# First batch re-ordered: one engine subtracts, loads and the down products change places

## The chip, the cores and the metric

The kernel runs on one core of a Trainium2 chip. The metric is device time in microseconds for one execution: 318.92 (median of three runs, 318.77 to 319.38).

## The reference, cut to what matters

There are B = 8 batches of a 256 x 256 matrix x. Each batch has a step number (1 to 98) and an expert label (0 to 2), both read from tables in memory.

```
h   = x + T[step-1] @ x                              # 256 x 256
ffn(h, wi0, wi1, wo) = (gelu(h@wi0) * (h@wi1)) @ wo   # inner width 1024
e = ffn(h, Wi0[label], Wi1[label], Wo[label]);  s = ffn(h, sWi0, sWi1, sWo)
w = softmax(relu([e[row 0], s[row 0]] @ g0) @ g1)     # two numbers per batch
out = h + w[0]*e + w[1]*s
```

## The kernel before

Every product is of fp32 numbers split in two parts: HI (ScalarE copies the number into the fp32r type) and LO (a subtraction, number minus HI). TensorE then makes three passes, HI*HI, HI*LO and LO*HI. So every tensor that TensorE reads is first copied by ScalarE and then subtracted, by VectorE or by GpSimd.

**Weights.** A net's weights come in six pieces of 512 KB: k = 0, 1 (the left halves of Wi0 and Wi1), 2, 3 (the right halves), 4, 5 (the halves of Wo). Piece (n, k) is piece k of net n: n = 0 is the shared net, kept for all batches, and n = b + 1 is the expert of batch b. There is one landing buffer raw[k] for each k, so piece (n+1, k) is loaded only when the subtraction of (n, k) is done (`piece_split[k]`, line 254). The shared pieces 0 and 1 come as two quarters each (`load_first`), each 256 KB.

**A batch.** TensorE runs eight up tiles (`up_tile`, line 629): tiles 0 to 3 of the shared net, 4 to 7 of the expert. Each is 12 matmuls into up_gate and 12 into up_lin. ScalarE takes the gelu of up_gate, VectorE multiplies by up_lin (line 532), ScalarE and VectorE split the product (lines 405, 519). Tile t waits for the multiplication of tile t-2. Then 96 matmuls (`down_chunk`, line 648) make two row chunks c of two nets: c0 shared, c0 expert, c1 shared, c1 expert. The signal `down_ready[0]` follows the second of these. It releases the gate: ScalarE copies a row (line 434), GpSimd spreads it over the partitions, VectorE reduces it (line 550 and on), GpSimd sums, VectorE and ScalarE form the softmax.

**The next batch's h.** After tile 6 TensorE makes the next h (`h_product`, line 621). VectorE adds x and transposes it in blocks (lines 501, 493), SyncE's DMAs write it to memory and read it back turned (lines 272, 277), ScalarE makes its HI part (line 391, behind the gate row's copy) and VectorE its LO part (line 505, behind the gate's small operations up to line 560). The next batch's tile 0 waits for that LO part.

**The start and the first batch.** SyncE issues the tables, the identity, x, and, after it has waited for the step table, T of batch 0 in two halves, the quarters of the shared Wi, (0,2), (0,3), the next T (eight DMAs), the next x, then (1,0), (1,1), (0,4), (0,5), (1,2), (1,3), g0, g1, (1,4), (1,5). TensorE meanwhile multiplies the identity by itself (`stay_warm`: `FILL[0]` times before T is turned by `turn_T0`, `FILL[1]` times behind it), then makes hT directly (`hT_product`), then the rows of h (`product_rows`), then the tiles. In the first batch GpSimd makes nine of the LO parts: the two quarters of piece (0,1) and the seven pieces of `POOL_PIECES`; VectorE makes the others.

**What sets the order.** Each engine runs its own written list; `pieces_before` says before which tile ScalarE and VectorE take which piece. TURN_T and SPLIT_T say after which tile the next T is turned and split.

Of the kernel before, what the change touches and what calls it, by code (L numbers as in the profile page):

```python
# [13 lines left out]
def conditioned_residual_kernel(nc, x, itok_t, itok_e, T, Wi0, Wi1, Wo, sWi0, sWi1, sWo, g0, g1, out):  # L14
# [25 lines left out]
    FILL = (5, 3, 3)  # L40
# [4 lines left out]
    TURN_T, SPLIT_T = {"first": 0, "middle": 2}, {"first": 2, "middle": 4}  # L45
    H_TILE = 6
    POOL_PIECES = ((0, 3), (1, 1), (0, 4), (0, 5), (1, 3), (1, 4), (1, 5))
# [6 lines left out]
    with ExitStack() as ctx:  # L54
# [71 lines left out]
        ones_made, ident_landed, library_loaded = sem("ones_made"), sem("ident_landed"), sem("library_loaded")  # L126
        first_landed = [sem(f"first{m}_landed") for m in range(2)]
# [95 lines left out]
        def _(sp):  # L223
            sp.dma_start(steps_sb[:, :], itok_t.rearrange("(o b) -> o b", o=1)).then_inc(steps_landed, 16)
            sp.dma_start(ident, eye).then_inc(ident_landed, 16)
            sp.dma_start(x_sb[:, :, :], x[0:1, :, :].rearrange("o (c p) d -> p (o c) d", p=P)).then_inc(x_landed, 16)
            sp.dma_start(labels_sb[:, :], itok_e.rearrange("(o b) -> o b", o=1)).then_inc(labels_landed, 16)

            def load_x(b):
                wait(sp, h_done, b)  # L230
                if is_first(b - 1):
                    sp.wait_ge(x_lo_done, 1)
                sp.dma_start(x_sb[:, :, :], x[bass.ds(b, 1), :, :].rearrange("o (c p) d -> p (o c) d", p=P)
                             ).then_inc(x_landed, 16)
# [48 lines left out]
            def load_first(q):  # L283

                for m, src in enumerate((sWi0, sWi1)):
                    sp.dma_start(quarter(raw_view(m), q),  # L286
                                 src[:, q * HALF // 2:(q + 1) * HALF // 2].rearrange("(c p) n -> p c n", p=P)
                                 ).then_inc((first_landed, raw_landed)[q][m], 16)
# [9 lines left out]
            sp.wait_ge(labels_landed, 16)  # L298
            label = expert_of(0)
            for k in WI_HALF0:  # L300
                load_piece(1, k, label)
            for k in WO:
                load_piece(0, k)
            for k in WI_HALF1:
                load_piece(1, k, label)
# [32 lines left out]
        @block.gpsimd  # L338
        def _(pool):
            nc.gpsimd.memset(ones[:, :], 1.0).then_inc(ones_made, 1)  # L340
            pool.wait_ge(ones_made, 1)
            nc.gpsimd.partition_all_reduce(lmax[:, :], ones[:, :], P, bass.bass_isa.ReduceOp.add
                                           ).then_inc(library_loaded, 1)


            def first_lo(q):
                pool.wait_ge((first_hi_done, hi_done)[q][1], 1)
                nc.gpsimd.tensor_tensor(quarter(piece_dst(True, 1, LO), q), quarter(raw_view(1), q),
                                        quarter(piece_dst(True, 1, HI), q).bitcast(FP32), ALU.subtract
                                        ).then_inc((first_split, piece_split)[q][1], 1)  # L350

            first_lo(0)
            first_lo(1)
# [18 lines left out]
        def _(act):  # L372
# [8 lines left out]

            def keep_h(b):

                act.wait_ge(h_done, b + 1)
                wait(act, final_done[SC - 1], b)
                nc.scalar.copy(h_keep[:, :, :], h_sb[:, :, :]).then_inc(h_kept, 1)
# [21 lines left out]
            def batch(kind, b):  # L408
                sets = pieces_before(kind, b)
                for t in range(TILES):  # L410
                    for n, k in sets.get(t, ()):
                        piece_hi(n, k)
                    act.wait_ge(gate_ready, TILES * b + t + 1)
                    wait(act, prod_lo_done, TILES * b + t - 1)
                    nc.scalar.activation(prod[:, t % 2], up_gate[t % 2][:, :, :], ACT.Gelu_apprx_tanh  # L415
                                         ).then_inc(gelu_done, 1)
                    if t > 0:
                        prod_hi(b, t - 1)
                    if t == 1:
                        keep_h(b)  # L420
                    if t == SPLIT_T.get(kind):
# [31 lines left out]
            x_hi(0)  # L453
            for r in range(SC):
                act.wait_ge(of_half(r, tT_ready), 1)
                nc.scalar.copy(rows0(tT_split, HI, r), turned_rows0(r)).then_inc(of_half(r, tT_hi_done), 1)
            first_hi(0, 0)
            first_hi(0, 1)
            for kc in range(DC):
                act.wait_ge(of_half(kc, hT_ready), 1)  # L460
                nc.scalar.copy(hT_split[:, HI, kc, :], hT0_rows(kc)).then_inc(of_half(kc, hT_hi_done), 1)
            first_hi(1, 0)
# [5 lines left out]
        def _(dve):  # L468
# [20 lines left out]
            def turn_h(b):  # L489
                dve.wait_ge(h_done, b + 1)  # L490
# [17 lines left out]
            def piece_lo(n, k):  # L508
                if isinstance(n, int) and (n, k) in POOL_PIECES:
                    return  # L510
# [11 lines left out]
            def batch(kind, b):  # L522
                sets = pieces_before(kind, b)
                for t in range(TILES):
                    for n, k in sets.get(t, ()):
                        piece_lo(n, k)
                    if t == H_TILE + 1 and kind != "last":
# [14 lines left out]
                for n, k in sets.get(TILES, ()):  # L542
                    piece_lo(n, k)
                if kind == "first":
                    dve.wait_ge(g0T_done, DC)
# [41 lines left out]

            x_lo(0)
            for r in range(SC):
# [3 lines left out]
            def first_lo(q):  # L593
                dve.wait_ge((first_hi_done, hi_done)[q][0], 1)
                nc.vector.tensor_tensor(quarter(piece_dst(True, 0, LO), q), quarter(raw_view(0), q),
                                        f32(quarter(piece_dst(True, 0, HI), q)), ALU.subtract
                                        ).then_inc((first_split, piece_split)[q][0], 1)

            first_lo(0)
# [4 lines left out]
            first_lo(1)  # L604
            for r in range(SC):
                dve.wait_ge(of_half(r, h_ready), 1)
                nc.vector.tensor_copy(h_sb[:, r], h_rows0[r][:, 0, :]).then_inc(of_half(r, h_done), 1)
# [4 lines left out]
        def _(pe):  # L612
# [35 lines left out]
            def down_chunk(c, net):  # L648
# [3 lines left out]
                for i, (f, l, r) in enumerate(terms):  # L652
                    last = nc.tensor.matmul(down[c][:, col, :], prod_split[:, net, l, f, c * P:(c + 1) * P],  # L653
# [3 lines left out]
            def batch(kind, b):  # L657
                pe.wait_ge(hT_lo_done, b + 1)
                for t in range(TILES):
                    up_tile(kind, b, t)  # L660
                    if t == H_TILE - 1 and kind == "first":
                        turn_g0()
                    if t == H_TILE and kind != "last":
                        h_product(b + 1)

                if kind == "first":
                    for k in WO:
                        pe.wait_ge(piece_split[k], 1)
# [3 lines left out]
                down_chunk(0, SHARED)  # L672
                pe.wait_ge(prod_lo_done, TILES * (b + 1))
                for k in WO:
                    pe.wait_ge(piece_split[k], b + 2)
# [5 lines left out]
            def stay_warm(n):  # L681

                for _ in range(n):
                    nc.tensor.matmul(up_lin[1][:, 0, 0:P], ident, ident, start=True, stop=True)
# [24 lines left out]

            pe.wait_ge(ident_landed, 16)  # L710
            stay_warm(FILL[0])
# [9 lines left out]
            for r in range(SC):  # L721
                product_rows(h_rows0[r][:, 0, :], r).then_inc(of_half(r, h_ready), 1)
# [25 lines left out]
```

## Time and profile before

| | |
|---|---|
| time, median of three runs | 318.92 us |
| profiled execution: time / span | 319.14 / 317.0 us |
| TensorE busy | 299.5 us of the span, 94% |
| VectorE, ScalarE, GpSimd busy | 209.6, 171.0, 33.2 us |
| mean granted TensorE clock | 0.984 |
| DMA | 39.02 MB, mean 123 GB/s |

Busy time of TensorE is the time in which some matmul is in flight. A time in the trace counts from the first instruction. The span leaves out what lies around it, 2.1 us here. A source line that is reached through a helper stands for all its callers, so the tile's name tells which one it is.

### The profile page before, as it was taken

The numbers are of one execution on the slowest core, as the hardware profiler recorded it, in microseconds if no ns is written. First come the engines' busy times: TensorE is split into PE (matmuls) and PEld (weight loads), VectorE is DVE, ScalarE is ACT, GpSimd is POOL, SyncE is SP. The second block draws the span as 40 slices with busy tenths as digits, with TensorE's granted clock in tenths as the row PEclk, the third lists the DMA queues.
The fourth block names the chain that finished last, engine by engine and source line by source line (L and its number), as shares of the span: only waits on it lengthen the run. The fifth ranks groups of instructions, "written<-read, shape, count | busy, mean of one in ns | idle before, by whom it ended". The sixth has DMA issues, their size and how long they took to land.

```text
span 317.0 us, 6580 instructions
## 1 busy us (share of the span) xinstructions
PE 299.5 (94%) x2442; PEld 298.2 (94%) x2442; DVE 209.6 (66%) x351; ACT 171.0 (54%) x269; POOL 33.2 (10%) x31
## 2 busy tenths in 40 slices
PE   6957299999999999999999999999999999999995
PEld 5957299999999999999999999999999999999995
DVE  1528955489737885488827896388827797378625
ACT  3529153486426862387435862387425873377431
POOL 0337650100010000100001000100001000100000
PEclk9997789999999999999999999999999999999999
DMA  5886672546153641635152541636252551310000
GB/s 149 223 274 225 194 269 71 132 126 208 37 146 84 195 135 45 154 108 191 64 153 79 172 158 33 165 99 197 68 147 68 179 168 33 99 35 0 2 0 33
DMA packets 48526, 39.02 MB, mean 123 GB/s; under 512 B 17412, under 2 KB 39812, under 8 KB 48516
## 3 DMA queue, kind: packets, MB, share of 16 engines
q1 hardware_dynamic: 48516, 38.88, 41.4%
q8 instruction: 7, 0.11, 0.2%
q14 instruction: 3, 0.02, 0.0%
HBM read 34.93 MB, written 3.93 MB: 123 GB/s over the span
## 4 chain that ended last, share of the span: by engine, by line
PE 85%; SPq 4%; DVE 3%; issue 3%; DMA 2%; ACT 2%; POOL 0%; POOLq 0%; DVEq 0%; ACTq 0%
PE up_gate L644 27%; PE down L653 27%; PE up_lin L644 27%; PE front L617 3%; DMA raw<-in_L_cond_Wi_dram 2%; SPq L248 2%; DVE wi_split L512 1%; ACT wi_split L400 1%; SPq L286 1%; DVE prod L532 0%; SPq L237 0%; DVE tT_split L479 0%; ACT prod L415 0%; SPq L266 0%; DVE x_split L474 0%
## 5 line engine op out<-in xcount | busy, mean ns | idle before, releaser
L644 PE MATMUL up_gate<-hT_split,wi_split 128*128 128x256 f32 x768 | 105.5, 288 | 10.9 <-DVE prod L532 10.9
L644 PEld LDWEIGHTS up_gate<-hT_split,wi_split 128*128 128x128 f32 x768 | 99.0, 196 | 11.7 <-DVE prod L532 11.5
L644 PE MATMUL up_lin<-hT_split,wi_split 128*128 128x256 f32 x768 | 103.1, 284 | 0.0
L644 PEld LDWEIGHTS up_lin<-hT_split,wi_split 128*128 128x128 f32 x768 | 97.5, 193 | 0.0
L653 PE MATMUL down<-wo_split,prod_split 128*128 128x256 f32 x768 | 93.5, 283 | 0.0
L653 PEld LDWEIGHTS down<-wo_split,prod_split 128*128 128x128 f32 x768 | 92.7, 192 | 0.0
L415 ACT ACTIVATE prod<-up_gate 128x512 f32<-128x512 f32 x64 | 38.2, 597 | 58.9 <-PE up_gate L644 44.1
L532 DVE TENSOR_TENSOR prod<-up_lin,prod 128x512 f32<-128x512 f32 x64 | 44.2, 690 | 37.8 <-PE up_lin L644 29.8
L519 DVE TENSOR_TENSOR prod_split<-prod,prod_split 128x512 fp32r<-128x512 f32 x64 | 45.8, 716 | 0.7
L512 DVE TENSOR_TENSOR wi_split<-raw,wi_split 128x1024 fp32r<-128x1024 f32 x31 | 39.7, 1281 | 9.0 <-ACT wi_split L400 9.0
L405 ACT CAST prod_split<-prod 128x512 fp32r<-128x512 f32 x64 | 39.2, 613 | 9.0 <-DVE prod L532 9.0
L400 ACT CAST wi_split<-raw 128x1024 fp32r<-128x1024 f32 x34 | 35.6, 1047 | 8.5 <-DMA raw<-in_L_cond_Wi_dram 5.6
L550 DVE SCALAR_TENSOR_TENSOR z_terms<-gate_in,g0T_sb 128x512 f32<-128x512 f32 x16 | 10.4, 689 | 41.1 <-POOL gate_in L365 41.1
L365 POOL PARTITION_BROADCAST gate_in<-gate_row x8 | 6.4, 795 | 236.1 <-ACT gate_row L434 236.1
L434 ACT COPY gate_row<-down 1x512 f32<-1x512 f32 x8 | 4.6, 576 | 34.7 <-PE down L653 34.7
L400 ACT CAST wo_split<-raw 128x1024 fp32r<-128x1024 f32 x18 | 18.9, 1049 | 0.0
L512 DVE TENSOR_TENSOR wo_split<-raw,wo_split 128x1024 fp32r<-128x1024 f32 x14 | 17.1, 1220 | 0.0
L617 PE MATMUL front<-x_split,tT_split 128*128 128x256 f32 x90 | 12.1, 283 | 0.0
L415 ACT ACT_TABLE_LOAD x7 | 9.0, 1283 | 5.2 <-PE up_gate L644 5.2
L617 PEld LDWEIGHTS front<-x_split,tT_split 128*128 128x128 f32 x90 | 11.4, 192 | 0.0
L442 ACT ACTIVATE lexp<-lshift 128x2 f32<-128x2 f32 x8 | 1.6, 204 | 18.0 <-DVE lshift L569 18.0
L474 DVE TENSOR_TENSOR x_split<-x_sb,x_split 128x512 fp32r<-128x512 f32 x8 | 7.7, 962 | 5.4 <-ACT x_split L376 5.4
(61 smaller groups left out, 141.0 us busy)
## 6 DMA issues: line engine op xcount, KB each, us to landing
raw<-in_L_cond_Wi_dram SPq DMA_DIRECT2D x32, 512.0 KB, 4.6
raw<-in_L_cond_Wo_dram SPq DMA_DIRECT2D x16, 512.0 KB, 4.3
x_sb<-in_x_dram SPq DMA_DIRECT2D x8, 256.0 KB, 2.8
out_dram<-out_sb SPq DMA_DIRECT2D x16, 128.0 KB, 1.8
T_blocks<-in_L_cond_T_dram SPq DMA_DIRECT2D x56, 32.0 KB, 2.2
h_spill<-h_blocks SPq DMA_DIRECT2D x28, 64.0 KB, 1.8
hT_blocks<-h_spill SPq DMA_DIRECT2D x7, 256.0 KB, 2.8
raw<-in_L_cond_sWi_dram SPq DMA_DIRECT2D x4, 256.0 KB, 4.7
```

The lines of the kernel that those rows point to most:

```text
L365: nc.gpsimd.partition_broadcast(gate_in[:, :], gate_row[0:1, :], P).then_inc(gate_in_ready, 1)
L400: nc.scalar.copy(piece_dst(is_shared(n), k, HI), raw_view(k)).then_inc(hi_done[k], 1)
L405: nc.scalar.copy(prod_split[:, net, HI, tt * FPT:(tt + 1) * FPT, :], prod[:, t % 2]).then_inc(prod_hi_done, 1)
L415: nc.scalar.activation(prod[:, t % 2], up_gate[t % 2][:, :, :], ACT.Gelu_apprx_tanh).then_inc(gelu_done, 1)
L474: nc.vector.tensor_tensor(x_split[:, LO], x_sb[:, :, :], f32(x_split[:, HI]), ALU.subtract).then_inc(x_lo_done, 1)
L512: nc.vector.tensor_tensor(piece_dst(is_shared(n), k, LO), raw_view(k), f32(piece_dst(is_shared(n), k, HI)), ALU.subtract).then_inc(piece_s ...
L519: nc.vector.tensor_tensor(prod_split[:, net, LO, fs, :], prod[:, t % 2], f32(prod_split[:, net, HI, fs, :]), ALU.subtract).then_inc(prod_l ...
L532: nc.vector.tensor_tensor(prod[:, t % 2], up_lin[t % 2][:, :, :], prod[:, t % 2], ALU.mult).then_inc(prod_done, 1)
L550: nc.vector.scalar_tensor_tensor(out=z_terms[:, m, :], in0=gate_in[:, :], scalar=1.0, in1=g0T_sb[:, m, :], op0=ALU.mult, op1=ALU.mult, acc ...
L617: last = nc.tensor.matmul(dst, tT_split[:, l, j, c * P:(c + 1) * P], x_split[:, r, j, :], start=i == 0, stop=i == len(terms) - 1)
L644: last = nc.tensor.matmul(bank[:, j, :], wi_split[m][:, net, l, c, f * P:(f + 1) * P], hT_split[:, r, c, :], start=i == 0, stop=i == len(t ...
L653: last = nc.tensor.matmul(down[c][:, col, :], prod_split[:, net, l, f, c * P:(c + 1) * P], wo_split[:, net, r, f, :], start=i == 0, stop=i ...
```

## The change

- GpSimd makes no LO part any more; `POOL_PIECES` is gone, and VectorE makes all of them (`first_lo(q, m)`, `piece_lo`).
- SyncE: x is issued before the identity; the first quarters of the shared Wi are issued before the wait for the step table; all shared pieces and (1,0) to (1,3) are issued before the next T and the next x, which stand ahead of g0, g1, (1,4), (1,5).
- The pieces are taken one per tile: (0,2), (0,3), (1,0), (1,1), (1,2), (1,3), (0,4), (0,5), and (1,4), (1,5) behind the last tile. T of batch 1 is turned after tile 6 and split after tile 7.
- TensorE: the fill uses a zeroed part of `part` (VectorE zeroes it, `warm_made`) and does not wait for the identity; FILL goes from (5, 3) to (20, 2). Of the rows of h, half 0 is made before tile 0 and half 1 after tile 1; ScalarE copies them from PSUM into `h_keep` after tile 2 (VectorE's two copies to h_sb go). g0 is turned after tile 6 instead of tile 5.
- First batch, end: shared c0, then the next h, then shared c1, expert c0, expert c1. The waits for the Wo pieces are spread over the halves of the chunks. VectorE does the next h's add and transposes between the LO parts of (1,4) and (1,5).

```diff
-    FILL = (5, 3, 3)
+    FILL = (20, 2)
-    TURN_T, SPLIT_T = {"first": 0, "middle": 2}, {"first": 2, "middle": 4}
+    TURN_T, SPLIT_T = {"first": 6, "middle": 2}, {"first": 7, "middle": 4}
...
-                return {0: [(0, 2), (0, 3)], 1: [(1, 0)], 2: [(1, 1), (0, 4)], 3: [(1, 2), (0, 5)], 4: [(1, 3)],
-                        5: [(1, 4)], 6: [(1, 5)]}
+                return {0: [(0, 2)], 1: [(0, 3)], 2: [(1, 0)], 3: [(1, 1)], 4: [(1, 2)], 5: [(1, 3)], 6: [(0, 4)],
+                        7: [(0, 5)], TILES: [(1, 4), (1, 5)]}
...
             sp.wait_ge(steps_landed, 16)
             load_T(0)
-            load_first(0)
             load_first(1)
-            for k in WI_HALF1:
+            for k in WI_HALF1 + WO:
                 load_piece(0, k)
+            sp.wait_ge(labels_landed, 16)
+            label = expert_of(0)
+            for k in WI_HALF0 + WI_HALF1:
+                load_piece(1, k, label)
             load_T(1)
             load_x(1)
...
-            for n, k in POOL_PIECES:
-                pool.wait_ge(hi_done[k], n + 1)
-                nc.gpsimd.tensor_tensor(piece_dst(is_shared(n), k, LO), raw_view(k),
-                                        piece_dst(is_shared(n), k, HI).bitcast(FP32), ALU.subtract
-                                        ).then_inc(piece_split[k], 1)
...
                 if kind == "first":
+                    piece_lo(1, WO[0])
+                    h_add(b + 1)
+                    turn_h(b + 1)
+                    piece_lo(1, WO[1])
...
-                    if t == H_TILE and kind != "last":
+                    if t == H_TILE and kind == "middle":
                         h_product(b + 1)
...
-                down_chunk(0, SHARED)
+                down_chunk(kind, 0, SHARED)
+                if kind == "first":
+                    h_product(b + 1)
+                    down_chunk(kind, 1, SHARED)
                 pe.wait_ge(prod_lo_done, TILES * (b + 1))
...
-                down_chunk(0, EXPERT).then_inc(down_ready[0], 1)
-                wait(pe, final_done[1], b)
-                down_chunk(1, SHARED)
-                down_chunk(1, EXPERT).then_inc(down_ready[1], 1)
+                down_chunk(kind, 0, EXPERT).then_inc(down_ready[0], 1)
+                if kind != "first":
+                    pe.wait_ge(final_done[1], b)
+                    down_chunk(kind, 1, SHARED)
+                down_chunk(kind, 1, EXPERT).then_inc(down_ready[1], 1)
...
+            pe.wait_ge(warm_made, 1)
+            stay_warm(FILL[0])
             pe.wait_ge(ident_landed, 16)
-            stay_warm(FILL[0])
```

## Rows read from the trace of the kernel before

**Rows 1.** The page: TensorE's busy tenths in forty slices of the span.

```profile
PE   6957299999999999999999999999999999999995
```

**Rows 2.** Waits of 0 to 64 us: who <- for whom: us, times, longest.

```profile
PE up_gate L644 <- DVE prod L532: 10.9, 3, 5.7
```

**Rows 3.** The chain that ended last, in order of time: start us, us, what.

```profile
16.20 6.27 DMA raw<-in_L_cond_Wi_dram
...
34.55 3.35 DVE wi_split L512
...
47.04 1.44 PE front L617 x12
...
51.36 11.52 PE down L653 x96
```

**Rows 4.** Timeline, start to first tile: start us, us, instructions [idle <- releaser].

```profile
0.70 1.28 ACT L446 ACT_TABLE_LOAD   x1 [0.70 <-PEq L738]
...
2.89 2.21 PEld L684 LDWEIGHTS up_lin<-ident_split 128*128 128x128 f32 x10 [2.89 <-DMA ident_split<-eye]
...
5.51 0.69 PE L690 MATMUL front<-ident_split,T_sb 128*128 128x128 f32 x2
...
7.98 1.71 PE L698 MATMUL down<-tT_split,x_split 128*128 128x256 f32 x12
...
11.13 1.67 PE L644 MATMUL up_gate<-hT_split,wi_split 128*128 128x256 f32 x12
```

**Rows 5.** Lines 684 (all) and 644 (25 to 27.4 us): duration ns min/median/max.

```profile
L684 PE MATMUL up_lin<-ident_split x16: 354/421/582, 2.9 to 7.9; 128*128 128x128 f32 x16
...
L644 PE MATMUL up_gate<-hT_split,wi_split x9: 415/415/580, 25.4 to 27.3; 128*128 128x256 f32 x9
```

**Rows 6.** Windows: length, busy of PE, PEld, DVE, ACT, POOL, PEclk, DMA, GB/s.

```profile
2.50:5.00 2.50, 2.11 (x10) 2.11 (x10) 0.00 (x0) 0.23 (x1) 0.00 (x0) 1.00 0.65 158
...
25.00:27.50 2.50, 2.05 (x9) 2.05 (x10) 1.02 (x3) 2.50 (x5) 1.42 (x1) 0.53 1.00 341
...
30.00:32.50 2.50, 2.50 (x23) 2.50 (x22) 2.50 (x2) 2.50 (x4) 2.50 (x2) 1.00 0.05 14
```

**Rows 7.** Timeline: VectorE's subtractions and GpSimd's subtractions.

```profile
14.80 1.23 DVE L512 TENSOR_TENSOR wi_split<-raw,wi_split 128x1024 fp32r<-128x1024 f32 x1 [2.23 <-ACT wi_split L400]
...
28.42 5.65 POOL L356 TENSOR_TENSOR wo_split<-raw,wo_split 128x1024 fp32r<-128x1024 f32 x2
...
28.94 2.90 DVE L474 TENSOR_TENSOR x_split<-x_sb,x_split 128x512 fp32r<-128x512 f32 x1
```

**Rows 8.** DMA, single issues at 3.9, 4.3, 6.8, 8.1, 16.2 us: KB, us to landing.

```profile
T_sb<-in_L_cond_T_dram SPq DMA_DIRECT2D x1, 128.0 KB, 2.2
...
raw<-in_L_cond_sWi_dram SPq DMA_DIRECT2D x1, 256.0 KB, 4.3
...
raw<-in_L_cond_sWi_dram SPq DMA_DIRECT2D x1, 512.0 KB, 8.5
...
T_blocks<-in_L_cond_T_dram SPq DMA_DIRECT2D x1, 32.0 KB, 6.1
...
raw<-in_L_cond_Wi_dram SPq DMA_DIRECT2D x1, 512.0 KB, 6.3
```

**Rows 9.** Timeline, end of the first batch; then landing of line 277's DMAs.

```profile
50.06 1.80 SPq L272 DMA_DIRECT2D h_spill<-h_blocks  x4
...
53.20 0.37 SPq L277 DMA_DIRECT2D hT_blocks<-h_spill  x1
...
57.16 0.58 ACT L434 COPY gate_row<-down 1x512 f32<-1x512 f32 x1 [4.34 <-PE down L653]
...
60.78 0.69 DVE L505 TENSOR_TENSOR hT_split<-hT_blocks,hT_split 128x512 fp32r<-128x512 f32 x1
...
62.60 1.51 PEld L644 LDWEIGHTS up_gate<-hT_split,wi_split 128*128 128x128 f32 x12
...
DMA to landing us min/median/max: 2.6/2.8/4.7
```

More of the change, by code:

```diff
@@ L126, in conditioned_residual_kernel @@
         ones_made, ident_landed, library_loaded = sem("ones_made"), sem("ident_landed"), sem("library_loaded")
+        warm_made = sem("warm_made")
         first_landed = [sem(f"first{m}_landed") for m in range(2)]
@@ L223, in _, with load_first @@
         def _(sp):
+            def load_first(q):
+                for m, src in enumerate((sWi0, sWi1)):
+                    sp.dma_start(quarter(raw_view(m), q),
+                                 src[:, q * HALF // 2:(q + 1) * HALF // 2].rearrange("(c p) n -> p c n", p=P)
+                                 ).then_inc((first_landed, raw_landed)[q][m], 16)
             sp.dma_start(steps_sb[:, :], itok_t.rearrange("(o b) -> o b", o=1)).then_inc(steps_landed, 16)
+            sp.dma_start(x_sb[:, :, :], x[0:1, :, :].rearrange("o (c p) d -> p (o c) d", p=P)).then_inc(x_landed, 16)
             sp.dma_start(ident, eye).then_inc(ident_landed, 16)
-            sp.dma_start(x_sb[:, :, :], x[0:1, :, :].rearrange("o (c p) d -> p (o c) d", p=P)).then_inc(x_landed, 16)
+            load_first(0)
             sp.dma_start(labels_sb[:, :], itok_e.rearrange("(o b) -> o b", o=1)).then_inc(labels_landed, 16)
             def load_x(b):
-                wait(sp, h_done, b)
-                if is_first(b - 1):
+                if isinstance(b, int) and b == 1:
                     sp.wait_ge(x_lo_done, 1)
+                else:
+                    sp.wait_ge(h_done, b - 1)
                 sp.dma_start(x_sb[:, :, :], x[bass.ds(b, 1), :, :].rearrange("o (c p) d -> p (o c) d", p=P)
@@ L343, in _ @@
                                            ).then_inc(library_loaded, 1)
[L346 to L353, printed above, removed]
-            for n, k in POOL_PIECES:
-                pool.wait_ge(hi_done[k], n + 1)
-                nc.gpsimd.tensor_tensor(piece_dst(is_shared(n), k, LO), raw_view(k),
-                                        piece_dst(is_shared(n), k, HI).bitcast(FP32), ALU.subtract
-                                        ).then_inc(piece_split[k], 1)
             for b in range(B):
@@ L380, in T_hi, with keep_h_rows0 @@
                 nc.scalar.copy(tT_split[:, HI], tT_sb[:, :, :]).then_inc(tT_hi_done, 1)
+            def keep_h_rows0():
+                for r in range(SC):
+                    act.wait_ge(of_half(r, h_ready), 1)
+                    last = nc.scalar.copy(h_keep[:, r, :], h_rows0[r][:, 0, :])
+                last.then_inc(h_kept, 1)
             def keep_h(b):
-                act.wait_ge(h_done, b + 1)
-                wait(act, final_done[SC - 1], b)
+                act.wait_ge(h_done, b)
+                act.wait_ge(final_done[SC - 1], b)
                 nc.scalar.copy(h_keep[:, :, :], h_sb[:, :, :]).then_inc(h_kept, 1)
@@ L418, in batch @@
                         prod_hi(b, t - 1)
-                    if t == 1:
+                    if t == 1 and kind != "first":
                         keep_h(b)
+                    if kind == "first" and t == 2:
+                        keep_h_rows0()
                     if t == SPLIT_T.get(kind):
@@ L453, in _ @@
             x_hi(0)
+            first_hi(0, 0)
             for r in range(SC):
@@ L456, in _ @@
                 nc.scalar.copy(rows0(tT_split, HI, r), turned_rows0(r)).then_inc(of_half(r, tT_hi_done), 1)
-            first_hi(0, 0)
             first_hi(0, 1)
+            first_hi(1, 0)
             for kc in range(DC):
@@ L461, in _ @@
                 nc.scalar.copy(hT_split[:, HI, kc, :], hT0_rows(kc)).then_inc(of_half(kc, hT_hi_done), 1)
-            first_hi(1, 0)
             first_hi(1, 1)
@@ L489, in turn_h @@
             def turn_h(b):
-                dve.wait_ge(h_done, b + 1)
+                dve.wait_ge(h_done, b)
                 wait(dve, hT_landed, 16 * (b - 1))
@@ L508, in piece_lo @@
             def piece_lo(n, k):
-                if isinstance(n, int) and (n, k) in POOL_PIECES:
-                    return
                 dve.wait_ge(hi_done[k], n + 1)
@@ L526, in batch @@
                         piece_lo(n, k)
-                    if t == H_TILE + 1 and kind != "last":
+                    if t == H_TILE + 1 and kind == "middle":
                         h_add(b + 1)
@@ L541, in batch @@
                 prod_lo(b, TILES - 1)
-                for n, k in sets.get(TILES, ()):
-                    piece_lo(n, k)
                 if kind == "first":
+                    piece_lo(1, WO[0])
+                    h_add(b + 1)
+                    turn_h(b + 1)
+                    piece_lo(1, WO[1])
                     dve.wait_ge(g0T_done, DC)
@@ L586, in batch, with first_lo @@
                                                    ).then_inc(final_done[c], 1)
+            def first_lo(q, m):
+                dve.wait_ge((first_hi_done, hi_done)[q][m], 1)
+                nc.vector.tensor_tensor(quarter(piece_dst(True, m, LO), q), quarter(raw_view(m), q),
+                                        f32(quarter(piece_dst(True, m, HI), q)), ALU.subtract
+                                        ).then_inc((first_split, piece_split)[q][m], 1)
+            nc.vector.memset(part[:, 0, 0:P], 0.0).then_inc(warm_made, 1)
             x_lo(0)
+            first_lo(0, 0)
             for r in range(SC):
@@ L592, in _ @@
                                         ALU.subtract).then_inc(of_half(r, tT_lo_done), 1)
[L593 to L599, printed above, removed]
+            first_lo(0, 1)
             for kc in range(DC):
@@ L603, in _ @@
                                         ALU.subtract).then_inc(of_half(kc, hT_lo_done), 1)
[L604 to L607, printed above, removed]
+            first_lo(1, 0)
+            first_lo(1, 1)
             over_batches(dve, batch)
@@ L646, in up_tile, with down_chunk @@
                     last.then_inc(ready, 1)
-            def down_chunk(c, net):
+            def down_chunk(kind, c, net):
                 col = {EXPERT: 0, SHARED: 1}[net]
@@ L652, in down_chunk @@
                 for i, (f, l, r) in enumerate(terms):
+                    if kind == "first" and c == 0 and i % (len(terms) // 2) == 0:
+                        pe.wait_ge(piece_split[WO[f // FPH]], 2 if net == EXPERT else 1)
                     last = nc.tensor.matmul(down[c][:, col, :], prod_split[:, net, l, f, c * P:(c + 1) * P],
@@ L660, in batch @@
                     up_tile(kind, b, t)
-                    if t == H_TILE - 1 and kind == "first":
+                    if t == 1 and kind == "first":
+                        h_rows0_product(1)
+                    if t == H_TILE and kind == "first":
                         turn_g0()
-                    if t == H_TILE and kind != "last":
+                    if t == H_TILE and kind == "middle":
                         h_product(b + 1)
                 if kind == "first":
-                    for k in WO:
-                        pe.wait_ge(piece_split[k], 1)
                     pe.wait_ge(g0T_done, DC)
@@ L671, in batch @@
                 wait(pe, final_done[0], b)
-                down_chunk(0, SHARED)
+                down_chunk(kind, 0, SHARED)
+                if kind == "first":
+                    h_product(b + 1)
+                    down_chunk(kind, 1, SHARED)
                 pe.wait_ge(prod_lo_done, TILES * (b + 1))
-                for k in WO:
-                    pe.wait_ge(piece_split[k], b + 2)
-                down_chunk(0, EXPERT).then_inc(down_ready[0], 1)
-                wait(pe, final_done[1], b)
-                down_chunk(1, SHARED)
-                down_chunk(1, EXPERT).then_inc(down_ready[1], 1)
+                if kind != "first":
+                    for k in WO:
+                        pe.wait_ge(piece_split[k], b + 2)
+                down_chunk(kind, 0, EXPERT).then_inc(down_ready[0], 1)
+                if kind != "first":
+                    pe.wait_ge(final_done[1], b)
+                    down_chunk(kind, 1, SHARED)
+                down_chunk(kind, 1, EXPERT).then_inc(down_ready[1], 1)
             def stay_warm(n):
+                warm = part[:, 0, 0:P]
                 for _ in range(n):
-                    nc.tensor.matmul(up_lin[1][:, 0, 0:P], ident, ident, start=True, stop=True)
+                    nc.tensor.matmul(up_lin[1][:, 0, 0:P], warm, warm, start=True, stop=True)
             def turn_T0(r):
@@ L708, in turn_g0, with h_rows0_product @@
                     last.then_inc(g0T_ready, 1)
+            def h_rows0_product(r):
+                product_rows(h_rows0[r][:, 0, :], r).then_inc(of_half(r, h_ready), 1)
+            pe.wait_ge(warm_made, 1)
+            stay_warm(FILL[0])
             pe.wait_ge(ident_landed, 16)
-            stay_warm(FILL[0])
             for r in range(SC):
@@ L720, in _ @@
                 hT_product(kc)
-            for r in range(SC):
-                product_rows(h_rows0[r][:, 0, :], r).then_inc(of_half(r, h_ready), 1)
+            h_rows0_product(0)
             pe.wait_ge(half[hT_lo_done], 1)
```

14 lines of the change are left out of this document (removed).

## The prediction

> **What bounds the kernel now.** I read the page first: TensorE is busy for 299.5 of 317.0 us, and its slices of 7.9 us are at 9 from the sixth on, so what is lost is lost in the first 40 us [rows 1]. The waits say how: three waits for the multiplication of line 532, 10.9 us in all, the longest 5.7 [rows 2]. The chain of waits shows what stands behind them: 6.27 us for the landing of (1,0), and VectorE subtractions that take 3.35 us, where the same operation takes 1.23 at 14.8 us [rows 3, 7]. From 38.6 us on TensorE never waits again and each batch follows the last without a gap. So each microsecond by which batch 1's first tile (62.60 us, [rows 9]) starts earlier comes off the time, and the forecast is the new start of that tile. TensorE's price is 0.12 us a record (96 in 11.52, [rows 3]): 2.88 for a tile of 24, 2.88 for a down chunk, 1.44 for h.
>
> **Why the long subtractions go.** From 28.42 to 34 us GpSimd subtracts, and inside that stretch a 128x512 subtraction of VectorE takes 2.90 us; one elsewhere takes 0.69. DMA is at 14 GB/s between 30 and 32.5 us, so it is not DMA that slows it [rows 6, 7, 9]. The change takes all of GpSimd's subtractions away. VectorE then has per tile one piece (1.23), a multiplication and a LO part (both 128x512, taken as 0.69): 2.6, under TensorE's 2.88. So the nine added subtractions (seven pieces of 1.23, two quarters of about 0.69: 10.0 us) lie beside TensorE; if the cover were gone, tiles would go at VectorE's pace. GpSimd keeps only the gate's two steps of each batch, which no longer stand behind a subtraction.
>
> **Start.** The fill no longer waits for the identity (2.89 us) but for a small VectorE fill; ScalarE's first work stands at 0.70 [rows 4], so I take 1.0. 20 products are 40 records (5 were 10, [rows 4]). The ten loads took 2.21 us, 0.22 each. Though the granted clock reads 1.00 there, I take this to be the lower level, 1.2 GHz: the records last 421 ns, as line 644's do (415) where the granted clock is 0.53 [rows 5, 6]. In the kernel before the pace changed about when hT began, 7.98 us, 5.1 after the fill's start [rows 4].
> The Trainium skill (TensorE: Matmul & The Clock Gate, Part 1) says that the default state is throttled and activity releases it; the durations agree with it and the column does not.
> With 5.1 us at 0.22 (23 records) and 17 at 0.12 the fill ends at 8.2. Bounds: a rise two us sooner gives 7.2; none at all gives 9.8.
> T now stands behind two quarter issues (about 0.5 each): issued at 4.4, alone it lands 2.2 later, 6.6; the quarters ahead (issued at 2.0, 2.5; 4.3 to landing) land at 6.3 and about 7, so T's halves come at 7 to 8.2 [rows 8], with the fill. From T's turning to hT were 2.47 us; at the higher clock I take 2.1, so hT starts at 10.3. From hT to tile 0 were 3.15 [rows 4]; half of h's rows (0.72) has moved behind tile 1, leaving 2.45: **tile 0 at 12.75**, 1.6 later than before.
>
> **Tiles.** Tiles 0 to 6 take 20.2 and the moved rows 0.72, with 0.15 for joints: tile 6 ends at E = 33.8. What could stop them is a late piece. (1,0) waits on SyncE for the labels (long there) and for VectorE's subtraction of the first piece's second quarter, 13.5; with the 6.3 of before it lands at 19.8 [rows 8]. VectorE has then to subtract it (with ScalarE's copy about 2.3) and multiply by the start of tile 4, 25.0: there are 2 us to spare. T of batch 1 (eight slow issues) follows at about 18 and is wanted at E. g0 is wanted at E too.
>
> **The end of the first batch.** From E: g0's eight transposes (about 0.9), tile 7 (2.88), shared c0 (2.88), h (1.44), three chunks (8.64): 16.75, and 0.25 because VectorE's T split comes last of its list and h waits for it. Down ends at E+17.0. Two chains decide when tile 0 of batch 1 may start:
> - The gate. From the row's copy (57.16) to the end of hT's LO part (61.47) were 4.31 us, and it hid behind two chunks (5.76) [rows 9]. Now only one chunk (2.88) stands behind `down_ready[0]`, at E+14.1: LO ends at E+18.4. This alone is a new wait of 1.5 us that the new order S,S,E,E makes.
> - The way of h through memory. Before, the write was issued 1.58 us after the last h matmul (48.48 to 50.06) and the read 3.14 after that, landing 2.8 later [rows 3, 9]. Now the LO part of (1,4) is in the way (0.4 more): issued at E+10.3. Without traffic the read lands at E+16.3, earlier than the gate. But traffic there is: (1,5) can be issued only at E+4.1, when (0,5) is subtracted, and SyncE sends (2,0) to (2,3) straight behind, (2,4) at E+8.8. Six times 524 KB at 341 GB/s [rows 6] is 9.2 us from about E+5.5, so the queue empties at about E+14.7, landing 1.4 later. A small block lands a little ahead of a large one issued before it: the T block (8.1 + 6.1 = 14.2) against (0,3) (6.8 + 8.5 = 15.3) [rows 8]. I take the write as landed at E+15.7, the read 2.9 later at E+18.6, two passes of about 0.7 behind: **tile 0 at E+20.0** = 53.8, a stall of 3.0 us.
> The Trainium skill (DMA: Bandwidth & Descriptors, Queues, rings and completion order) says that each engine takes one ring's descriptors in order; by that the write stands wholly behind (2,4). The T block's landing shows completion a little out of order, which the same section allows.
> The clock: the longest idle time, 5.7 us, and the one before 25 us (4.6) were followed by stretches at the lower level (0.53 at 25 us, nine records in 2.05 us, [rows 2, 6]). Some 14 records at 0.22 instead of 0.12 cost 1.4. Whether an idle 3.0 us is enough no row shows: 0 to 1.5; I take 1.4.
> Effective start 55.2 against 62.6: **7.4 us off**. Behind it nothing changes: the later batches' code and loads are as before.
>
> **Sum.** 319.14 (the profiled execution: span 317.0 and 2.14 around it) less 7.4 is 311.74; that run lies 0.22 over the median, so the forecast is **311.5 us**. Of the 15 us that stalls and the low clock cost before, the late start gives back 1.6, and the handover 4.4 with its clock.
>
> **Rivals.**
> - *The write overtakes, or the queue is emptier.* Then only the gate binds: tile 0 at 33.8 + 18.5 = 52.3, no fall of the clock; 10.3 off, 308.6. For it: TensorE's start may also be early (fill done at 7.2). Against it: 3 MB within E+4 to E+14. 0.20.
> - *Strict order in the queue.* The write lands behind (2,4), about E+17, and the read takes 4.7, the longest in the trace [rows 9]: tile 0 at E+23.3 = 57.1 and 1.5 of clock; 4 off, 314.9. A fill at the lower clock to its end (1.6 later) adds to it. 0.15.
> - *VectorE becomes the bound (slower).* If the 3.35 us of a piece comes from ScalarE's or DMA's traffic and not from GpSimd, a tile takes 3.35 + 0.69 + 0.69 = 4.73 instead of 2.88: eight tiles 14.8 more, 7.4 slower than before, about 326. It turns from gain to loss where a piece takes over 2.4 us (7.4 over eight tiles is 0.92; 2.88 + 0.92 - 1.38). For it: ten pieces now run on one engine with six loads in flight. Against it: 1.23 at 14.8 us with DMA and ScalarE busy and GpSimd not yet on a piece. 0.08.
> - *It does not do what it says*: (1,0) and (1,1), issued only behind a subtraction, land as late as before (22.5) and the stall just moves; with the 8.5 of a loaded queue (1,0) lands at 22.0 and tile 4 can still start at 25.0, so it needs a landing worse than any 512 KB here, some 7 us more, to end at no change. 0.03.
>
> **How the numbers follow.** Likeliest 0.54, its own range 309.8 to 313.2 (fill 1 us earlier or 1.6 later, clock 0 to 1.5). A measurement tells 0.2% (0.6 us) from no change. Faster: 0.54 + 0.20 + 0.15 = 0.89; same 0.03; slower 0.08. The range reaches over the first two rivals, 308.0 to 316.0, and leaves out the last two and a little of each end.
>
> **What would show it.** Tile 0 at 12 to 13.5 us, with hT at 10 to 10.8; VectorE's pieces all near 1.23; no wait of TensorE over 0.5 us between tile 0 and the end of batch 0's down; that end at 50 to 52 us; then one wait of 1.5 to 5 us for hT's LO part, its releaser telling gate (line 560 just before it) from queue (hT's landing just before line 391); the granted clock low or not behind it; batch 1 to the end as long as before. Wrong would be: waits for line 532 in the tiles, a fill that ends after 10 us, or a clock that falls in batch 0.

## The result and the profile after

The changed kernel takes 315.25 us (median of four runs, 314.51 to 315.77) against 318.85 (317.93 to 319.38): a ratio of 0.989, 95% interval 0.986 to 0.992. That is faster, by 3.6 us where 7.4 were forecast: a little under half.

The page of the changed kernel: TensorE's busy tenths and the granted clock in forty slices of 7.8 us.

```profile
PE   8899995799999999999999999999999999999995
...
PEclk9999999599999999999999999999999999999999
```

The holes of the third to fifth slices [rows 1] are gone; there is one new hole at 51 to 57 us, and the clock's only low slice is behind it. The waits of the first 64 us (who <- for whom: us, times, longest) name it:

```profile
PE up_gate L633 <- DVE hT_split L494: 5.8, 1, 5.8
...
SPq L286 <- DMA h_spill<-h_blocks: 6.4, 1, 6.4
```

The three waits for the multiplication, 10.9 us [rows 2], have become one for hT's LO part, 5.8 us. The chain of waits around it (start us, us, what):

```profile
34.33 0.88 PE down L703 x8
...
42.53 0.70 DVE h_sb L490
43.26 0.78 DVE h_blocks L482 x2
44.06 0.33 SPq L281
...
45.49 7.06 DMA h_spill<-h_blocks
52.57 2.86 DMA hT_blocks<-h_spill
55.45 0.63 ACT hT_split L378
56.10 0.70 DVE hT_split L494
56.93 2.92 PE up_gate L633 x12
59.85 2.37 PE up_lin L633 x12
62.23 1.43 PE up_gate L633 x12
```

Tile 6 ends at 34.33 (E). The four parts of the write of h are issued from 44.06 (E+9.7) on, the last at 45.49, and that one lands 7.06 us later, at 52.55. The gate is long done: the row's copy stands at 48.29 and VectorE's last operation before the LO part ends at 51.92. The two halves of the tile behind the wait take 2.92 and 2.37 instead of 1.44 each: 2.4 us more. Of these, 0.25 stand behind such a wait at the full clock too (1.69 in experiment 1); the other 2.2 are the low clock. So the effective start of batch 1 is 56.93 + 2.41 = 59.3 against 62.6 [rows 9], 3.3 off; the spans differ by 3.5.

What lay in the queue, from the landings of single issues of the changed kernel at 42.44 us ((2,4)) and at 44.06 (the write's first part), and its windows (columns as in [rows 6]):

```profile
raw<-in_L_cond_Wo_dram SPq DMA_DIRECT2D x1, 512.0 KB, 9.4
...
h_spill<-h_blocks SPq DMA_DIRECT2D x1, 64.0 KB, 6.4
```

```profile
46.00:50.00 4.00, 4.00 (x35) 4.00 (x35) 0.11 (x1) 0.58 (x1) 0.79 (x1) 1.00 1.02 342
...
51.00:51.50 0.50, 0.13 (x2) 0.00 (x0) 0.43 (x4) 0.00 (x0) 0.00 (x0) 1.00 0.23 65
51.50:52.00 0.50, 0.00 (x0) 0.00 (x0) 0.39 (x2) 0.00 (x0) 0.00 (x0) 1.00 0.14 42
...
52.00:54.00 2.00, 0.00 (x0) 0.00 (x0) 0.00 (x0) 0.00 (x0) 0.40 (x1) 1.00 0.12 35
56.00:58.00 2.00, 1.07 (x5) 1.08 (x6) 1.15 (x4) 1.97 (x6) 0.00 (x0) 0.50 0.70 138
```

(2,4) lands at 51.9. The write's parts, issued 1.6 to 3.0 us behind it, land at 50.4, 50.7, 51.05 and 52.55: three of them ahead of the piece, the last behind it, and SyncE's read waits for all four. Before, no load was in flight at that point (the last had landed at 49.0), and the whole of the write took 3.1 us from first issue to last landing [rows 9]. From 46 to 50 us the 16 DMA engines were busy throughout, at 342 GB/s; then their mean share fell to 0.23 and 0.14, so the write's last part landed in the tail of the queue, behind its time at the full rate. At 52 to 54 us they were nearly idle (35 GB/s), while TensorE waited.

The start and the first tiles, from the timeline of the changed kernel (start us, us, instructions [idle <- releaser]):

```profile
1.02 7.50 PEld L681 LDWEIGHTS up_lin<-part 128*128 128x128 f32 x40 [1.02 <-DVE part L583]
...
8.76 0.20 PEld L687 LDWEIGHTS front<-ident_split,T_sb 128*128 128x128 f32 x2 [0.24 <-issue]
...
10.60 1.66 PE L695 MATMUL down<-tT_split,x_split 128*128 128x256 f32 x12 [0.54 <-DVE tT_split L588]
...
13.23 1.66 PE L633 MATMUL up_gate<-hT_split,wi_split 128*128 128x256 f32 x12 [0.25 <-issue]
```

Tile 0 starts at 13.23 (12.75 forecast). The line of VectorE's 128x1024 subtractions (duration ns min/median/max) shows none stretched, where the kernel before had one of 3353:

```profile
L499 DVE TENSOR_TENSOR wi_split<-raw,wi_split x34: 1182/1217/1226, 14.8 to 285.3; 128x1024 fp32r<-128x1024 f32 x34
```

### The profile page after: what moved, and what is told of

It reads as the page before. It is cut to its first block, busy times and chain, and to the rows that moved or that the text cites. A ratio compares the mean times of both kernels' runs of the same rounds, so it can differ in the third digit from the quotient of the medians.

```text
span 313.5 us, 6625 instructions
## 1 busy us (share of the span) xinstructions
PE 302.2 (96%) x2470; PEld 301.3 (96%) x2470; DVE 209.4 (67%) x359; ACT 171.3 (55%) x270; POOL 12.4 (4%) x22
## 4 chain that ended last, share of the span: by engine, by line
PE 92%; DMA 3%; DVE 1%; issue 1%; ACT 1%; SPq 0%; POOL 0%; DVEq 0%; POOLq 0%; ACTq 0%
PE up_gate L633 30%; PE up_lin L633 30%; PE down L644 25%; PE front L606 3%; PE up_lin L681 2%; DMA h_spill<-h_blocks 2%; DMA hT_blocks<-h_spill 1%; PE down L695 1%; SPq L281 0%; PE down L703 0%; POOL gate_in L345 0%; DVE h_blocks L482 0%; DVE tT_split L588 0%; DVEq L53 0%; PE spare L606 0%
## 5 line engine op out<-in xcount | busy, mean ns | idle before, releaser
L633 PE MATMUL up_gate<-hT_split,wi_split 128*128 128x256 f32 x768 | 104.0, 285 | 6.1 <-DVE hT_split L494 5.8
L633 PEld LDWEIGHTS up_gate<-hT_split,wi_split 128*128 128x128 f32 x768 | 97.8, 194 | 6.4 <-issue 6.4
L506 DVE TENSOR_TENSOR prod_split<-prod,prod_split 128x512 fp32r<-128x512 f32 x64 | 43.6, 681 | 0.6
L499 DVE TENSOR_TENSOR wi_split<-raw,wi_split 128x1024 fp32r<-128x1024 f32 x34 | 41.2, 1211 | 1.9 <-ACT wi_split L387 1.9
L499 DVE TENSOR_TENSOR wo_split<-raw,wo_split 128x1024 fp32r<-128x1024 f32 x18 | 21.9, 1216 | 0.5 <-ACT wo_split L387 0.5
L429 ACT ACT_TABLE_LOAD x8 | 10.3, 1283 | 0.1
```

What stands on the lines that cost most here:

```text
L429: nc.scalar.activation(act_warm[:, :], ones[:, :], ACT.Exp).then_inc(exp_warm_done, 1)
L499: nc.vector.tensor_tensor(piece_dst(is_shared(n), k, LO), raw_view(k), f32(piece_dst(is_shared(n), k, HI)), ALU.subtract).then_inc(piece_s ...
L506: nc.vector.tensor_tensor(prod_split[:, net, LO, fs, :], prod[:, t % 2], f32(prod_split[:, net, HI, fs, :]), ALU.subtract).then_inc(prod_l ...
L633: last = nc.tensor.matmul(bank[:, j, :], wi_split[m][:, net, l, c, f * P:(f + 1) * P], hT_split[:, r, c, :], start=i == 0, stop=i == len(t ...
```

## The experiments

All times are beside runs of the kernel before on the same chip; the ratio is to those runs, with its 95% interval. Lines have other numbers in each kernel.

**1. The write ahead of the pieces (swap_first).** Theory queue: the new wait is the write's, behind the pieces of expert 2. Rival: the gate sets that start.

```diff
-            with sp.Fori(0, B - 2) as b:
+            label = expert_of(1)
+            swap_h_blocks(1)
+            for k in range(0, 6):
+                load_piece(2, k, label)
+            load_T(2)
+            load_x(2)
+            store(0)
+            with sp.Fori(1, B - 2) as b:
                 load_expert(b + 1)
                 load_T(b + 2)
```

> The changed kernel, but SyncE issues the way of batch 1's h through memory (lines 281, 286) ahead of all six pieces of expert 2 instead of behind the fifth. Theory queue (the 5.8 us wait of TensorE at the start of batch 1 comes from the write that lands behind the pieces in SyncE's queue): issue to landing of the last write falls from 6.6 us to about 2, the read is issued at about 47.2 us instead of 52.57 and lands by 50.2; then the gate chain decides (row copy 48.29 + 4.3), tile 0 of batch 1 starts at about 52.7, a wait of 1.5 us, and the clock stays up: time 315.25 - 4.3 - 2.4 = 308.6, or about 310.5 if the clock still falls. Rival gate (the gate's small operations set that start, whatever the queue does): the start and the time stay, 315.2. Rival late pieces (pieces of expert 2, now issued 7 us later, are missed in batch 1): the wait at the start goes, but ScalarE and then TensorE wait for them in the first tiles of batch 1, and the time falls by less than 3 us.

309.08 us, 0.967 (0.962 to 0.971). The chain of waits at the same place:

```profile
48.16 0.58 ACT gate_row L430
48.82 0.81 POOL gate_in L352
49.76 1.32 DVE z_terms L546 x4
...
51.80 0.63 DVE hT_split L501
52.56 1.69 PE up_gate L640 x12
54.24 1.44 PE up_lin L640 x12
```

The chain no longer holds a DMA; it goes through the gate. TensorE waits 1.56 us instead of 5.8, the tile behind it runs at the full clock, and no later wait appears for the pieces, which are issued some 8.5 us later. That is 6.4 us of span for one move in SyncE's list. The write's landings fell to 1.8 to 3.0 us from issue, not to 2 all round, and the read was in at 51.05 instead of 50.2. With ScalarE's copy behind it, the way through memory ended together with the gate:

```profile
51.08 0.62 ACT L385 CAST hT_split<-hT_blocks 128x512 fp32r<-128x512 f32 x1 [2.35 <-DMA hT_blocks<-h_spill]
...
51.73 0.69 DVE L501 TENSOR_TENSOR hT_split<-hT_blocks,hT_split 128x512 fp32r<-128x512 f32 x1
```

So this run does not show by itself that the gate makes the 1.56 us; experiment 5 does.

**2. One piece fewer ahead (swap_at4).**

```diff
-            with sp.Fori(0, B - 2) as b:
+            label = expert_of(1)
+            for k in range(0, 4):
+                load_piece(2, k, label)
+            swap_h_blocks(1)
+            for k in range(4, 6):
+                load_piece(2, k, label)
...
+            with sp.Fori(1, B - 2) as b:
```

> The changed kernel, but the way of h through memory is issued behind the fourth piece of expert 2 instead of the fifth: one piece of 512 KB less ahead of the write. Theory queue, in strict order and at the 341 to 366 GB/s seen while it drains: the last write lands 1.4 to 1.5 us earlier (at about 51 us instead of 52.5), tile 0 of batch 1 starts at about 55.4 instead of 56.9, time 313.8. If small writes were served in turns with the pieces: landing changes by less than 0.5 us, time 315. Theory of a fixed price (a write is slow while any load is in flight): no change.

314.69 us, 0.985 (0.981 to 0.990). The chain of waits:

```profile
45.42 6.08 DMA h_spill<-h_blocks
51.51 2.88 DMA hT_blocks<-h_spill
...
55.89 2.93 PE up_gate L642 x12
58.82 2.56 PE up_lin L642 x12
61.38 1.69 PE up_gate L642 x12
```

The last write lands 1.05 us earlier (51.5 against 52.55) and tile 0 starts as much earlier. But in this profile tile 6 had ended 0.25 earlier already (34.08), so the piece is worth 0.8: more than turns would give and less than the 1.5 of strict order. In both runs the last part lands 0.7 to 0.8 behind the last piece ahead of it (50.72 here). Half a microsecond was given back by a longer stretch at the low clock (2.93 + 2.56 + 1.69 against 2.92 + 2.37 + 1.43). The time is not to be told from the changed kernel's (0.986 to 0.992); the 0.8 rests on one profile of each.

**3. VectorE alone, in the kernel before (before_dve).** The part of the change that takes GpSimd off, with every order as it was.

```diff
-    POOL_PIECES = ((0, 3), (1, 1), (0, 4), (0, 5), (1, 3), (1, 4), (1, 5))
+    POOL_PIECES = ()
...
+            first_lo(0, 0)
+            first_lo(0, 1)
...
+            first_lo(1, 0)
+            first_lo(1, 1)
```

> The kernel before, with one part of the change alone: VectorE makes all LO parts, GpSimd none; every order is as before. Theory port (GpSimd's subtractions stretch VectorE's to 2.9 to 3.4 us): all of VectorE's 128x1024 subtractions take 1.23 and its 128x512 ones 0.69; the 5.7 us wait of TensorE before tile 5 and the low clock behind it go (7.4 us in all), the 4.6 us wait for the piece (1,0) before tile 3, which comes from the order of the loads, stays: 311.5, faster than the changed kernel. Rival (VectorE becomes the bound, or the stretch is due to ScalarE or DMA): subtractions stay long, time over 317.

312.76 us, 0.979 (0.976 to 0.982): faster than the whole change (0.986 to 0.992). It takes 6.75 us off the kernel before, where 7.4 were expected. The waits for line 530 (the multiplication) fall to half, the last of them from 5.7 to 0.8 us, and the subtractions are even:

```profile
PE up_gate L644 <- DVE prod L530: 5.3, 3, 2.7
```

```profile
25.32 2.70 PE L644 MATMUL up_gate<-hT_split,wi_split 128*128 128x256 f32 x12 [2.70 <-DVE prod L530]
...
33.60 0.62 PE L644 MATMUL up_gate<-hT_split,wi_split 128*128 128x256 f32 x3 [0.78 <-DVE prod L530]
```

```profile
L510 DVE TENSOR_TENSOR wi_split<-raw,wi_split x34: 1183/1221/1227, 15.6 to 282.3; 128x1024 fp32r<-128x1024 f32 x34
```

The tile that waits for (1,0) starts at 25.32, in the kernel before at 25.45: this wait stays, as expected, and is shorter only because the tile ahead of it began later. So GpSimd's subtractions stretched VectorE's, as forecast, and the other parts of the change together cost some 3 us more than they brought (spans 313.5 and 310.5). With the write ahead of the pieces (experiment 1, span 307.1) the same parts bring 3.4.

**4. GpSimd's parts given back, in the changed kernel (after_pool).**

```diff
+    POOL_PIECES = ((0, 3), (1, 1), (1, 3), (0, 4), (0, 5), (1, 4), (1, 5))
...
+            pool_first_lo(0)
+            pool_first_lo(1)
...
```

> The changed kernel with the same nine LO parts given back to GpSimd (two quarters, seven pieces, in the new order of the pieces). Theory port: VectorE's operations that fall into GpSimd's 2.4 to 2.8 us a piece take up to 3.4 us, TensorE waits for the multiplication in the tiles again, some 4 to 8 us in all, and the start of batch 1 moves with it: 318 to 323. Rival (the new order of loads and pieces alone removed those waits): VectorE's operations keep 0.69 and 1.23, time 315.

317.14 us, 0.992 (0.989 to 0.995), between the two times expected: the interval touches that of the changed kernel, its span is 1.5 longer. No wait came back in the tiles, which the theory had expected. Three of VectorE's operations were stretched: a piece at 14 us (1.79), and two at the end of the batch (1.07 and 2.88), the last on the way of h. VectorE's and GpSimd's rows there:

```profile
38.59 1.07 DVE L523 TENSOR_TENSOR prod_split<-prod,prod_split 128x512 fp32r<-128x512 f32 x1
...
40.79 2.88 DVE L523 TENSOR_TENSOR prod_split<-prod,prod_split 128x512 fp32r<-128x512 f32 x1
```

```profile
36.71 2.41 POOL L354 TENSOR_TENSOR wo_split<-raw,wo_split 128x1024 fp32r<-128x1024 f32 x1 [1.80 <-ACT wo_split L402]
...
40.36 2.76 POOL L354 TENSOR_TENSOR wo_split<-raw,wo_split 128x1024 fp32r<-128x1024 f32 x1 [1.25 <-ACT wo_split L402]
```

Both began while GpSimd was subtracting and ended 0.55 us behind its end, as did the 2.90 us one of the kernel before (31.84 against 31.29, [rows 7]): by these rows the stretch is a wait for the other engine's instruction, not a slower pace. Where VectorE began first, GpSimd's instruction was the longer one (2.90 at 32 us against 2.41). With the pieces spread one per tile the two seldom met. So whether they meet is a matter of times, and how much taking GpSimd off is worth depends on the order: 6.5 us of span in the old one, 1.5 in the new.

**5. h earlier (sf_h_early), and the LO part ahead of the gate (sf_h_early_ahead), on swap_first.**

```diff
-    TURN_T, SPLIT_T = {"first": 6, "middle": 2}, {"first": 7, "middle": 4}
+    TURN_T, SPLIT_T = {"first": 4, "middle": 2}, {"first": 5, "middle": 4}
...
-                    if t == H_TILE + 1 and kind == "middle":
+                    if t == H_TILE + 1 and kind != "last":
...
-                    h_add(b + 1)
-                    turn_h(b + 1)
...
-                    if t == H_TILE and kind == "middle":
+                    if t == H_TILE and kind != "last":
...
-                    h_product(b + 1)
```

> On top of the kernel with the memory way issued first: T of batch 1 turned after tile 4, split after tile 5, h of batch 1 made after tile 6 as in the other batches; the order of the down products stays S,S,E,E and hT's LO part stays behind the gate's operations. In that kernel the way through memory (hT landed at 51.08) and the gate (LO part could start at 51.8) ended within 0.7 us of each other; here h comes some 4 us earlier, so only the gate is left. Theory gate (S,S,E,E leaves one chunk, 2.88 us, to hide 4.3 us): the wait before tile 0 of batch 1 stays at 1.4 to 1.6 us, time 309. Rival memory way: the wait goes, 307.6. If VectorE, with two more operations in tiles 4 to 7, falls behind: waits of up to 1 us in the tiles, 310.

307.9 us, 0.967 (0.964 to 0.971). TensorE's waits:

```profile
PE up_gate L638 <- DVE hT_split L501: 1.5, 1, 1.5
```

The wait is as before, 1.5 us, though the read had landed at 44.68 and ScalarE could make hT's HI part right behind the row's copy (47.49 to 48.10): this is the gate alone. The time would have spoken for the other theory (307.6), but tile 0 began at 12.05, 1.05 earlier than in swap_first (13.10) with the same start, because T landed earlier in this profile; that is nearly all of the difference in span (1.3).

```diff
+                    hT_lo(b + 1)
...
-                if kind != "last":
+                if kind == "middle":
                     hT_lo(b + 1)
```

> The same, and in the first batch VectorE makes hT's LO part before it waits for the gate's row. Theory gate: with h early and the LO part ahead of the gate no wait is left before tile 0 of batch 1 (under 0.3 us, where swap_first has 1.56): 307.5. Rival memory way, or ScalarE's HI part behind the row's copy as the bound: a wait of 1 us or more stays, 308.5 to 309.

307.3 us, 0.964 (0.961 to 0.968), by the time alone not to be told from sf_h_early. The wait before tile 0 of batch 1 is gone; 0.5 us came back two tiles later, where the softmax's last operations now delay the multiplication:

```profile
PE up_gate L639 <- DVE prod L526: 0.5, 1, 0.5
```

**6. T ahead of the quarters (sf_start, on swap_first; sf_all, with all of 5).**

```diff
-    FILL = (20, 2)
+    FILL = (12, 2)
...
-            load_first(0)
...
             load_T(0)
+            load_first(0)
             load_first(1)
...
```

ScalarE's copies and VectorE's subtractions of T and hT also go ahead of those of the quarters.

> The kernel with the memory way issued first, and the start undone in part: T is issued ahead of the first quarters again, FILL is 12 instead of 20, and the copies and subtractions of T and hT stand ahead of the quarters'. Theory: in the changed kernel T landed at 8.7 to 8.85 us because two quarters stand ahead of it (4.2 from issue to landing instead of 2.2), and tile 0 began at 13.2 for that reason. Here T lands at 5.6 and 6.1, the fill (24 records of 0.213) ends at 6.15, hT starts at 8.5, tile 0 at 11.1 to 11.4; no wait comes back in the tiles: 307.1. Rival (the clock or the quarters set the start, not T): tile 0 not before 12.6, or a fall of the clock; time 308.5 to 309.5.

308.47 us, 0.968 (0.963 to 0.973): not to be told from swap_first. Tile 0 did start 2.35 us earlier than in the changed kernel (its row, and TensorE's longest wait):

```profile
10.88 1.67 PE L640 MATMUL up_gate<-hT_split,wi_split 128*128 128x256 f32 x12 [0.25 <-issue]
```

```profile
PE up_gate L640 <- DVE hT_split L501: 2.4, 1, 2.4
```

The start came earlier as the theory had it, though the run shortens the fill along with moving T and so does not tell these two apart. But of the 2.2 us against swap_first (tile 0 at 13.10) all but 0.3 was handed back. (1,0), issued at 11.74 behind all shared pieces, landed 8.35 us later and held ScalarE, so that h was made 1.8 us earlier and not 2.2. The wait before batch 1 rose from 1.56 to 2.45, since the write took 5.3 us to land with no load ahead of it in the queue. And two tiles of batch 1 (at 57.82 and 66.74 us) began some 0.6 later in all than they would without a gap.

All of that write but nine packets had been moved by 44.93 us. What the DMA engines did from 45.4 to 46.37 is one packet of 16 KB of instructions:

```profile
q8 instruction: 1, 0.02, 6.2%
```

The nine packets left of the write moved behind it, from 46.38 on, and the write was in at 47.42. In swap_first such a packet at 44.60 stands before the late share of the second part (2.92 us to landing) in the same way. That the loading of instructions held the write is argued from this order; no run here took it away.

> All three together: memory way first, h early with the LO part ahead of the gate, T ahead of the quarters. If the gains are independent (each only moves the same chain of TensorE): 315.25 - 6.2 - 1.5 - 2.0 = 305.5, faster than the kernel before by 4%. If a piece of expert 1 becomes late because the tiles start 2 us earlier, or VectorE falls behind in tiles 4 to 7: waits in the tiles and 306.5 to 308.

306.25 us, 0.961 (0.958 to 0.964), the lowest median of all: 0.75 us slower than the sum of the gains would give, with two waits for the multiplication (0.7 in all, 0.5 of it that of sf_h_early_ahead) and 1.0 for hT before the first tile of all.

## Why the prediction was wrong

The mechanism was right; the time from h to batch 1 (the handover) and the clock behind it were mis-sized, and the start a little.

- *VectorE's part* held: pieces at 1.2 us, no wait of TensorE between tile 0 and the end of down. The attribution to GpSimd held too (experiments 3, 4), though with GpSimd back the tiles did not stall.
- *Start.* 13.23 against 12.75. The fill is 40 records in 7.5 us and ended 0.3 late; T, forecast at 7 to 8.2, landed at 8.65 and 9.0, 4.2 and 3.9 from issue where 2.1 and 2.2 had been seen without the quarters ahead. Experiment 6, with T ahead of the quarters and a shorter fill, starts tile 0 at 10.88. Tile 6 ended at 34.33 instead of 33.8: 0.5 lost.
- *The handover, the step that failed.* The write's issue was forecast at E+10.3 and came at E+9.7. Its landing was forecast at E+15.7, with a small block overtaking a large one as the T block had; it came at E+18.2. The queue emptied late: the forecast has the large piece (2,4) in at E+16.1, and it came at E+17.5, 9.4 us from its issue. The sum took 341 GB/s throughout and left out the write's own 0.26 MB; from 40 to 50 us the queue moved 239, 285, 348, 319 and 366 GB/s in stretches of 2 us, 311 on average. The 1.4 from the queue's end to the landing stood in no row. And the overtaking held for three of the write's four parts (0.8 to 1.4 us ahead of the piece), but the last landed 0.7 behind it instead of 0.4 ahead. The read's 2.9 was right. Tile 0 stood at E+22.6 instead of E+20.0: **2.6 us**. The rival of strict order (E+23.3) was nearer in number, by luck: it had the write in at E+17, 1.2 too early, and the read at 4.7 instead of 2.9. Experiment 1 shows that these pieces are the cause, experiment 2 the size of one of them, 0.8 us.
- *The clock.* 1.4 was taken from one stretch of 14 records; nearly all 24 records of the tile ran low, 0.21 us apart: 2.4 with the 0.25 behind any wait, **1.0 more**. Behind waits of 1.56 us (experiment 1) and 2.45 (sf_start) the granted clock stayed at 1.00; behind one of 2.70 (experiment 3) part of a tile ran low.
- *The gate.* The 1.5 us that S,S,E,E makes was there, hidden under the longer wait: 1.56 in experiment 1, 1.5 in 5, gone when the LO part stood ahead of it.

0.5 + 2.6 + 1.0 make 4.1 of the 7.4. The prediction's closing account (15 us of stalls and low clock, 1.6 and 4.4 given back) would leave 9.0 and not 7.4: the stalls were 14.6 (51.5 from tile 0 to batch 1, less 36.9 of work), and it leaves out the moved rows and the joints, 1.1. The Trainium skill (DMA: Bandwidth & Descriptors, Queues, rings and completion order) says that each DMA engine consumes descriptors in ring order and that completion is not in order for one issuing engine. The trace agrees with both: the write as a whole was in behind the piece issued ahead of it (52.55 against 51.9), three of its parts before it.

## What to carry to other kernels

Here a small transfer on the critical path paid for what the same queue had been given before it (7.1 us to landing instead of 1.8). So list what the queue holds at its issue, the transfer's own bytes too, at the rate that the trace shows, and try issuing prefetches that nobody waits for behind it. When a stage is moved nearer to its consumer, count the cover that is left for each chain that starts in it: here five stretches of 2.88 us became three for h, and two became one for the gate. And measure one part of a change alone: here one part was worth more than the whole.

## What the hardware showed that was not expected

- The granted clock reads 1.00 from the start, but the fill's records in the first 6 us show the lower level, 1.2 GHz: 421 ns and 0.21 us apart, and 274 ns later in the same line. In the changed kernel the pace changed at about 6.8 us, 5.8 after TensorE's first record. The fill's line there (ns min/median/max):

```profile
L681 PE MATMUL up_lin<-part x44: 274/421/582, 1.0 to 9.8; 128*128 128x128 f32 x44
```

- A VectorE instruction on two SBUF tensors that meets a GpSimd subtraction waits for its end (2.88 instead of 0.68 us), while the multiplication, which reads one operand from PSUM, kept 0.69. The Trainium skill (GPSIMD Engine Reference, Specifications) lists the SBUF interfaces as shared with VectorE, with contention for instructions that have two SBUF inputs; the traces agree (2.88 against 0.69).
- T's landing differs between profiles of the same start code: 8.65 us for its first half in the changed kernel, 7.45 in sf_h_early, and with it tile 0 by 1.2 us (13.23 and 12.05).
